# Two graph layers: main slots of 160 edges with paired 64-row products, and DVE adding the far part

### What does this kernel compute?

```python
dst = minimum((50000 * uniform((50000,)) ** 2.0).astype(int32), 49999)   # sorted

h = relu(layernorm(x))
# layer 0: attention over all edges
hW = h @ W;  s1 = hW @ a1;  s2 = hW @ a2
att = softmax(leaky_relu(s1[src] + s2[dst], 0.2))          # over the 50,000 edges
x = x + segment_sum(att[:, None] * hW[src], dst)
# layer 1: messages and update
h = relu(layernorm(x))
m = gelu(concat([h[src], h[dst], edge_attr]) @ W1 + b1) @ W2 + b2
agg = segment_sum(m, dst) / maximum(count(dst), 1)
upd = gelu(concat([h, agg]) @ U1 + b3) @ U2 + b4
out = x + layernorm(upd + h) * gamma + beta
```

### What does the change do?

The main slot of a block takes 160 edges. The first 128 are handled as before. The last 32 of four blocks are loaded into one tile of 128 rows (`rest`, two blocks in each half of 64 rows), and each half is multiplied with a one-hot matrix for two blocks at once, 64 rows by 256 columns. Far slots begin after 160 edges. Scores and weights of the main slots are 160 wide, and `psB` in the score stage has one buffer in place of two. In the first aggregation the products with the identity and the copy by ACT go; DVE adds `pt` one group later, in two instructions, and the layer norm comes two groups later. Loads of `x4` and of half of `rest` are issued by ACT. In the update the sums in PSUM have one buffer per half in place of two whole ones.

```diff
+Q = 32
+WN = P + Q
-        local_rows = dram("local_rows", [SW, P])
+        local_rows = dram("local_rows", [SW, WN])
-                    link(nc.vector.tensor_scalar(n1[:, :], per[:, :], -1.0, 0.0, ALU.add, ALU.max))
+                    link(nc.vector.tensor_scalar(n1[:, :], per[:, :], -1.0 - Q, 0.0, ALU.add, ALU.max))
...
-                ohT = [sb(f"ohT{q}", [P, 4, P]) for q in range(4)]
+                ohT = [sb(f"ohT{q}", [P, 4, WN]) for q in range(4)]
-                psB = [ctx.enter_context(nc.psum_tensor(f"psB{u}", [P, P], F32)) for u in range(2)]
+                psB = ctx.enter_context(nc.psum_tensor("psB", [P, P], F32))
-                                past(pe, s2_ok, g6 - 1)
+                                past(pe, s2_ok, g6)
...
+        def quarter(k):
+
+            return 2 * (k % 2) + k // 2
# first aggregation, SyncE
+                            for k in range(2):
+                                sp.dma_start(rest[q][Q * quarter(k):Q * quarter(k) + Q, :], h_rows[P:EPAD][bass.ds(starts[k], Q), :]).then_inc(l_rest[q], 16)
+                            held(sp, l_aT, 2 * (g - 3))
                             sp.dma_start(pt[q][:, :, :], part_g[bass.ds(g, 1)].rearrange("g p j n -> (g p) j n")).then_inc(l_part[q], 16)
# first aggregation, TensorE
+                            past(pe, l_aT, 2 * (g - 1))
+                            pe.wait_ge(l_rest[q], 16 * K * turn)
+                            for h in range(2):
+                                nc.tensor.matmul(psA[q % 2][h][:, :, :], rest[q][2 * Q * h:2 * Q * h + 2 * Q, :],
+                                                 oh[q][2 * Q * h:2 * Q * h + 2 * Q, K:K + 2, :], start=True, stop=False)
                             pe.wait_ge(l_rows[q], 16 * K * turn)
-                            past(pe, l_aT, g - 1)
-                            pe.wait_ge(l_part[q], 16 * turn)
                             for k in range(K):
-                                nc.tensor.matmul(psA[q % 2][:, k, :], rows[q][:, k, :], oh[q][:, k, :], start=True, stop=False)
-                                ins = nc.tensor.matmul(psA[q % 2][:, k, :], ident[:, :], pt[q][:, k, :], start=False, stop=True)
+                                ins = nc.tensor.matmul(psA[q % 2][k % 2][:, k // 2, :], rows[q][:, k, :], oh[q][:, k, :], start=False,
+                                                       stop=(k // 2 == 1))
# first aggregation, ScalarE
-                            nc.scalar.copy(aT[q][:, :, :], psA[q % 2][:, :, :]).then_inc(l_aT, 1)
+                            for k in range(2, 4):
+                                act.dma_start(rest[q][Q * quarter(k):Q * quarter(k) + Q, :], h_rows[P:EPAD][bass.ds(starts[k - 2], Q), :]).then_inc(l_rest[q], 16)
+                            held(act, l_mm, g - 3)
+                            act.dma_start(x4[q][:, :, :], x_g[bass.ds(g, 1)].rearrange("g p j d -> (g p) j d")).then_inc(l_x[q], 16)
# first aggregation, VectorE
+                        if live(1):
+                            dve.wait_ge(l_agg, g1 + 1)
+                            dve.wait_ge(l_part[q1], 16 * turn1)
+                            past(dve, l_mm, g1 - 1)
+                            for h in range(2):
+                                nc.vector.tensor_tensor(aT[q1 % 2][:, h::2, :], psA[q1 % 2][h][:, :, :], pt[q1][:, h::2, :],
+                                                        ALU.add).then_inc(l_aT, 1)
+                            s = bass.ds(g, 1)
+                            nc.vector.tensor_scalar(oh[q][:, K:K + 2, :].rearrange("p s n -> p (s n)"), iota2[:, :], dloc_q[:, s], wgt_q[:, s], ALU.is_equal,
+                                                    ALU.mult).then_inc(l_oh, 1)
# update, TensorE (SyncE loads `rest` in four pieces; VectorE builds the wider one-hot and adds in two halves)
-                                past(pe, u_sum, g1 - 1)
+                                past(pe, u_sum, 2 * g1)
                                 pe.wait_ge(u_oh, g1 + 1)
+                                pe.wait_ge(u_rest[q1], 16 * K * turn1)
+                                for h in range(2):
+                                    nc.tensor.matmul(psA[h][:, :, :], rest[q1][2 * Q * h:2 * Q * h + 2 * Q, :],
+                                                     oh[q1][2 * Q * h:2 * Q * h + 2 * Q, K:K + 2, :], start=True, stop=False)
                                 pe.wait_ge(u_rows[q1], 16 * K * turn1)
                                 for k in range(K):
-                                    ins = nc.tensor.matmul(psA[q1 % 2][:, k, :], rows[q1][:, k, :], oh[q1][:, k, :], start=True, stop=True)
+                                    ins = nc.tensor.matmul(psA[k % 2][:, k // 2, :], rows[q1][:, k, :], oh[q1][:, k, :], start=False,
+                                                           stop=(k // 2 == 1))
```

More of the change, by code:

```diff
@@ L129, in gnn_kernel @@
         wgt = sb("wgt", [P, S])
+        iota2 = sb("iota2", [P, 2 * P])
+        dloc_q = sb("dloc_q", [P, NB // 4])
+        wgt_q = sb("wgt_q", [P, NB // 4])
         NQ = NB // 4
@@ L299, in _ @@
                     nc.vector.tensor_copy(iota_f[:, :], ramp_i[:, 0:P])
+                    nc.vector.tensor_copy(iota2[:, :], ramp_i[:, 0:2 * P])
                     nc.vector.tensor_copy(xf[:, :], xi[:, :])
@@ L349, in _ @@
                     link(nc.vector.tensor_tensor(shift[:, :], xend[:, :], nx[:, :], ALU.subtract))
-                    link(nc.vector.tensor_scalar(shift[:, :], shift[:, :], -float(P), float(P), ALU.mult, ALU.add))
+                    link(nc.vector.tensor_scalar(shift[:, :], shift[:, :], -float(P), float(WN), ALU.mult, ALU.add))
                     link(nc.vector.tensor_tensor(shift[:, :], shift[:, :], st[:, 0:NB], ALU.add))
@@ L562, in gnn_kernel @@
             base7 = sb("base7", [P, G7])
-            win = sb("win", [P, G7, P])
-            local = sb("local", [P, G7, P])
+            win = sb("win", [P, G7, WN])
+            local = sb("local", [P, G7, WN])
             h_a = sb("h_a", [P, NQ, 8], I32)
@@ L739, in gnn_kernel @@
             psS1 = front.enter_context(nc.psum_tensor("psS1", [P, 4, P], F32))
-            psSd = front.enter_context(nc.psum_tensor("psSd", [P, 4, P], F32))
+            psSd = [front.enter_context(nc.psum_tensor(f"psSd{c}", [P, 2, WN], F32)) for c in range(2)]
             s2all = sb_in(front)("s2all", [P, NB])
@@ L747, in gnn_kernel @@
                 hh = [sb(f"hh{r}", [P, 8, D]) for r in range(R)]
-                db = [sb(f"db{r}", [P, 4 * P]) for r in range(R)]
+                db = [sb(f"db{r}", [P, 4 * WN]) for r in range(R)]
                 hT = [sb(f"hT{q}", [P, 8, P]) for q in range(4)]
-                ohT = [sb(f"ohT{q}", [P, 4, P]) for q in range(4)]
+                ohT = [sb(f"ohT{q}", [P, 4, WN]) for q in range(4)]
                 s2z = [sb(f"s2z{q}", [P, 4, ZW]) for q in range(4)]
@@ L922, in _ @@
                         nc.tensor.matmul(psS1[row_of, :, :], wa1z[:, 0:NQ], nought, start=True, stop=False)
-                        nc.tensor.matmul(psSd[row_of, :, :], wa1z[:, 0:NQ], nought, start=True, stop=False)
+                        for c in range(2):
+                            nc.tensor.matmul(psSd[c][row_of, :, :], wa1z[:, 0:NQ], nought[:, 0:2 * WN], start=True, stop=False)
                         for step in range(NQ + 7):
@@ L945, in _ @@
                                 for k in range(4):
-                                    ins = nc.tensor.matmul(psSd[row_of, k, :], s2z[g7 % 4][:, k, NQ - 1 - g7:2 * NQ - 1 - g7],
-                                                           ohT[g7 % 4][:, k, :], start=False, stop=(g7 == NQ - 1 and k == 3))
+                                    ins = nc.tensor.matmul(psSd[k // 2][row_of, k % 2, :], s2z[g7 % 4][:, k, NQ - 1 - g7:2 * NQ - 1 - g7],
+                                                           ohT[g7 % 4][:, k, :], start=False, stop=(g7 == NQ - 1 and k % 2 == 1))
                                 ins.then_inc(picked, 1)
@@ L961, in gnn_kernel @@
                 s2sel = sb("s2sel", [P, NX])
-                win_m = sb("win_m", [NQ, 4, P])
+                win_m = sb("win_m", [NQ, 4, WN])
                 win_f = sb("win_f", [NF, 4, P])
-                loc_m = sb("loc_m", [NQ, 4, P])
-                db = [sb(f"dbf{q}", [P, 4 * P]) for q in range(4)]
+                loc_m = sb("loc_m", [NQ, 4, WN])
+                db = [sb(f"dbf{q}", [P, 4, P]) for q in range(4)]
                 ohT = [sb(f"ohTf{q}", [P, 4, P]) for q in range(4)]
                 zcol = sb("zcol", [P, P])
-                sd_m = sb("sd_m", [NQ, 4, P])
-                ok_m = sb("ok_m", [NQ, 4, P])
-                w_m = sb("w_m", [NQ, 4, P])
+                sd_m = sb("sd_m", [NQ, 4, WN])
+                ok_m = sb("ok_m", [NQ, 4, WN])
+                w_m = sb("w_m", [NQ, 4, WN])
+                side = sb("side", [NQ, 2, 2, 2, Q])
                 sf = sb("sf", [P, NX])
@@ L999, in gnn_kernel @@
                 e_exp = sem("e_exp")
```

(65 more changed lines are left out.)

67 lines of the change are left out of this document (26 added, 41 removed).

### What did one profiled run look like?

How to read it: one execution, slowest core, us unless ns; L and a number is a source line. 1 busy time by engine, 2 the same in 40 slices (tenths; PEclk the granted TensorE clock), 3 DMA queues, 4 the chain that set the end, 5 groups by cost and what they waited for, 6 DMA issues and landing times. The chain is left out here.

```text
span 2929.3 us, 60409 instructions
## 1 busy us (share of the span) xinstructions
PE 2452.8 (84%) x13912; PEld 1830.2 (62%) x13912; DVE 1625.4 (55%) x6197; ACT 1120.3 (38%) x2563; POOL 1686.0 (58%) x1779
## 2 busy tenths in 40 slices
PE   1288888888658888887999999999765999999996
PEld 1166666678548788874555555555454777777774
DVE  6566666644756666661222222222264688888886
ACT  0277777740004455551222222222100455555554
POOL 0477777730323742227777777777433466666666
PEclk6588988885559999998999999999855999999998
DMA  9377777753559999995555555555355666666664
GB/s 370 110 209 206 207 210 211 205 155 108 171 151 296 339 333 318 316 302 145 150 158 151 157 150 157 152 156 152 108 173 152 188 200 199 202 203 198 200 198 132
DMA packets 675828, 578.29 MB, mean 197 GB/s; under 512 B 69279, under 2 KB 540745, under 8 KB 675716
## 3 DMA queue, kind: packets, MB, share of 16 engines
q1 hardware_dynamic: 530916, 341.46, 40.8%
q0 software_dynamic: 51648, 115.25, 14.0%
q10 hardware_dynamic: 93152, 120.16, 11.5%
HBM read 372.57 MB, written 204.03 MB: 197 GB/s over the span
## 5 line engine op out<-in xcount | busy, mean ns | idle before, releaser
L1572 POOL DMA_INDIRECT got<-part,idx_h x596 | 582.8, 978 | 181.5 <-issue 181.5
L817 POOL DMA_INDIRECT xx<-in_x,idx_t x392 | 377.0, 962 | 139.8 <-issue 118.3
L1651 DVE TENSOR_TENSOR mb<-psM,b2B 128x512 f32<-128x512 f32 x98 | 67.8, 691 | 540.4 <-PE psM L1609 540.4
L1400 POOL DMA_INDIRECT dst<-part,idx_h x188 | 178.2, 948 | 274.9 <-ACT ho L1435 164.2
L845 ACT ACTIVATE hh<-xx,nmr,rstd 128x128 f32<-128x128 f32 x784 | 311.0, 479 | 0.0
L1631 ACT ACTIVATE G<-psH,b1c 128x512 f32<-128x512 f32 x196 | 124.0, 683 | 432.0 <-PE psH L1603 432.0
L1806 ACT ACTIVATE z<-v,nmr,rstd 128x128 f32<-128x128 f32 x392 | 161.5, 482 | 281.8 <-DVE nmr L1833 281.8
L1248 PE MATMUL psAf<-ohf,rowsf 128*128 128x128 f32 x704 | 168.5, 416 | 102.8 <-DMA rowsf<-m_rows 46.3
L878 DVE BATCH_NORM_STATS2 stat<-xx 128x6 f32<-128x128 f32 x784 | 160.5, 277 | 164.0 <-issue 124.6
L1740 POOL TENSOR_TENSOR y<-z,gammaB 128x512 f32<-128x512 f32 x98 | 124.7, 1273 | 213.1 <-DVE o L1844 142.0
L1609 PEld LDWEIGHTS psM<-W2s,G 128*128 128x128 f32 x1568 | 182.3, 192 | 73.5 <-issue 73.5
(11 more groups left out here) (275 smaller groups left out, 5329.1 us busy)
## 6 DMA issues: line engine op xcount, KB each, us to landing
pt<-part SPq DMA_DIRECT2D x196, 256.0 KB
part<-ztile ACTq DMA_DIRECT2D x7, 3584.0 KB, 26.4
xx<-in_x SPq DMA_DIRECT2D x98, 256.0 KB
db<-local_rows SPq DMA_DIRECT2D x98, 256.0 KB
h_rows<-hh SPq DMA_DIRECT2D x98, 256.0 KB, 2.9
rows<-h_rows SPq DMA_DIRECT2D x392, 64.0 KB
x<-in_x SPq DMA_DIRECT2D x98, 256.0 KB
x1b<-xo ACTq DMA_DIRECT2D x98, 256.0 KB
```

The lines of the kernel that those rows point to most:

```text
L817: nc.gpsimd.indirect_dma_start(out=xx[g % 8][:, 4 + j, :], out_offset=None, in_=x[:, :], in_offset=bass.IndirectOffsetOnAxis(ap=idx_t[:, g ...
L1400: nc.gpsimd.indirect_dma_start(out=tile[:, :], out_offset=None, in_=h1[:, :], in_offset=bass.IndirectOffsetOnAxis(ap=idx_h[:, g, j, 1:2], ...
L1572: nc.gpsimd.indirect_dma_start(out=got[g % 3][:, c, j, :], out_offset=None, in_=h1[:, :], in_offset=bass.IndirectOffsetOnAxis(ap=idx_h[:, ...
```

### How long did it take before?

| what | value |
|---|---|
| median of three runs | 2930.22 us (2926.89 to 2939.03) |
| the profiled execution | 2930.81 us, span 2929.3 us |
| PE / DVE / ACT / POOL busy | 84% / 55% / 38% / 58% |
| mean granted TensorE clock | 0.886 of full speed |
| DMA, mean | 197 GB/s |

### Faster or slower?

New time over old: 1.008, so slower.

The changed kernel takes 2955.11 us (median of five runs, 2954.18 to 2959.84) against 2932.16 us for the kernel before in the same comparison. The ratio is 1.008, with a 95% interval from 1.0065 to 1.0094: slower by about 23 us. The forecast was 2910 us, with 2955 as the upper end of the range.

What follows compares the result with a forecast made beforehand. The prediction took PE to bound the update, full DMA engines the first aggregation, and the spill stages to lie alone on the path. Its terms, -88 + 55 + 5 + 8 = -20 us, gave 2910 us, range 2868 to 2955.

Steps and rivals of the forecast that it cites:

- The spill stages: Scoring and two far-sum stages: 8 rounds of far slots in place of 11, about 88 us off, all on the path.
- The scores and lists: Score stage: wider scoring and its longer chain of small operations add perhaps 8 us.
- The pair in the update: Update stage, limited by PE: overlapping 64-row products, half of 0.28 us, times four records, times 98 groups, +55 us.
- The strongest way to the other side: 64-row pairs do not overlap: update gains 102 us, first aggregation +15 us, about 2970 us; 0.23 chance given for slower overall.
- The first aggregation: First aggregation (443 us): DMA engines full at 317 GB/s, 5% more traffic; taken as +5 us, between -15 and +35.

### Why was the prediction wrong?

The prediction said that the kernel would get faster by 20 us: 88 us off in the spill stages, 55 us more in the update, 5 us more in the first aggregation and 8 us more in the scores. It got slower by 24 us in the profiled executions. The main cause is the price of the last 32 edges of each block in the two stages that sum them: 79 us in the update and 38 us in the first aggregation, against 96 us saved on the far slots. With their products alone left out of the update, that stage took 685 us in place of 748; with their loads alone left out of the first aggregation, that stage took 439 us in place of 485.

**The spill stages: right.** Eight rounds of far slots in place of eleven were forecast, and the trace shows 128 slots in place of 176. The saving was 19 + 38 + 39 = 96 us against 88 forecast. The scores and lists cost 6 us against 8.

**The pair in the update: right mechanism, wrong size, 55 us forecast and 79 measured.** The pair is two products of 64 rows and 256 columns, which overlap, in each group of four blocks. The step that failed is the scaling of a price. The 64-row pair of the messages (512 columns) took 0.28 us of busy time per record, and the prediction halved it for 256 columns. That share by columns leaves out what a pair costs whatever its columns. With the pair issued twice, the second pair added 40 us (0.41 us a group), close to the time of two 256-column products that overlap: a 512-column record of full height takes 0.43 us in this stage (0.85 us from the first record of the hidden layer's product to the first of the next, two records). The first pair costs 0.81 us, so about 0.40 us a group, 39 us in all, is fixed. In the order of time it lies before the pair (0.09 us), inside it (0.20) and in the products behind it (0.10). Weights for a product of 128 columns that follows at the same height are loaded 0.11 us ahead of it, but at the change from 128 to 64 rows and back the load begins only with its product. The Trainium skill says on its page TensorEngine Tiling (Array Packing), under Key Properties, that changing the tiling mode drains TensorE. The trace agrees, with those 0.40 us. With four products of full height in place of the pair the stage took 755 us against 748, so pairing gained only 7 us. The messages of the kernel before already showed the fixed part: 0.95 us from the last 128-row product to the pair and 1.06 us from the pair to the next product, where two 512-column records take 0.85.

**The strongest way to the other side** was that the pairs don't overlap, at 102 us for the update and 2970 us in all. That the time came near to it is luck: the pairs overlap, and the gain is eaten by the change of height, and the first aggregation lost more than the 15 us that this case had for it.

**The first aggregation: 5 us forecast, 38 measured.** The prediction took the DMA engines, full at 317 GB/s, for the limit, put the added loads at 5% more traffic, which alone would be 22 us of 443, and took 5 us without saying what makes up the difference. The step that failed is the limit. It left out SyncE, whose queue issues the loads one after the other, each issue taking about half a microsecond with its registers. The change gives this queue seven issues a group in place of six (two of the four small loads come, the load of `x` goes to ScalarE). In the middle of the stage the queue waited for nothing, before and after, and a group took as long as its instructions: 4.44 us before and 4.89 after, 44 us over 98 groups by estimate. TensorE waited 100 us for the small loads. With these loads left out, SyncE waited 0.6 us a group for a free buffer, TensorE waited for a one-hot of VectorE in every group, and the stage took 439 us. With their bytes halved and as many issues it stayed at 486.5 us, so bytes are not the price.

Packets aren't shown to be the price either, though the stage moves 430 to 436 of them a us before, after, and with the loads removed or halved: the share of the 16 engines fell from 1.02 to 0.95 of the stage while it grew by 38 us, and 256-byte packets took 18 ns of an engine where 512-byte packets took 28, without gain. VectorE, busy 98 us more than before (384 against 285 us), is not the limit of the changed kernel: without its wider one-hot the stage still took 490 us. The time that TensorE saved (369 us busy in place of 379) gave nothing back, since TensorE was waiting for loads.

What stays open: no run took an issue away from SyncE and left the packets, so that its queue sets the period is read from the traces and not tested. The same holds for the update without its pair, where 685 us stand against 669.5 before the change: there SyncE has eleven issues a group in place of seven and waits for nothing in the middle of the stage.

### What carries over to other kernels?

Read a price for a new kind of product from the order of time, from the last record of the neighbour before to the first record of the neighbour after, and split it into a part by columns and a part per change of height; a pair of half-height products pays only if its columns, or several pairs in a row, outweigh that change. Where loads are late, look at the queue that issues them before blaming the DMA engines: ask whether it ever waits, and count its issues a group, for a small load takes its place there like a large one. Work taken off a compute engine gives nothing back while that engine waits for loads. When work moves from a spill path that is run a few times to a main path that is run for every block, multiply its price by all the blocks, also by those whose extra room stays empty.

### What did the runs show of the hardware that was not expected?

A pair of 64-row products between 128-row products costs a fixed 0.40 us beside its columns (78.9 us for one pair in 98 groups, 40.3 us for a second pair right behind it).

SyncE takes about as long to issue a small load as a large one: 0.86 us for two of 16 KB, 0.85 us for two of 8 KB (the halved ones), 1.91 us for four of 64 KB, and 1.88 us for four of 64 KB in the update before the change, where the DMA share is 0.66.

Each group of four small loads of 32 rows adds 195 packets ((210715 - 191585) / 98), 67 more than its 128 rows; 63 of them are under 512 bytes ((21620 - 15448) / 98). The Trainium skill's page DMA: Bandwidth & Descriptors says, under Why a DMA increments its semaphore by 16 and not by 1, that each participating engine ends with a write to the semaphore. Sixteen for each of four loads would be 64, by estimate from that page, and the packets counted are in line with it.
